# Even experts' second projection in three rounded-part products with the weights stationary, and GpSimd's descriptor scratch halved

### Which function is being tuned?

```python
logits = x @ router_w + router_b                     # top 2 of 8 experts, softmax of the two
h = jnp.einsum('eti,eih->eth', einp2, w_c_fc) + b_c_fc     # 128 -> 512
g = jnp.einsum('eti,eih->eth', einp2, w_gate) + b_gate     # 128 -> 512
o = jnp.einsum('eth,eho->eto', jax.nn.silu(h * g), w_c_proj) + b_c_proj   # 512 -> 128
# each token: sum of its two experts' rows, times its shares, then a layer norm
```

### What does the change do?

The second projection of experts 0, 2, 4 and 6 is done in three rounded-part products for each chunk, with the weights stationary and the 308 slots as columns. Its weights are split in the head into `proj_hi` (ScalarE) and `proj_lo` (VectorE). ScalarE applies silu twice to each pair of chunks, once into the rounded `hidden_hi` and once in place, and VectorE subtracts to get `hidden_lo`, which lies in the memory of `prod`'s first half. The output has features as rows; ScalarE copies it with the bias and TensorE turns it back in three transposes, from which VectorE copies the rows. The odd experts keep the old form, with one `hidden` buffer in place of two. The scratch for GpSimd's DMA descriptors is set to 8192.

```diff
+SPLIT = E // 2
+
+assert SPLIT * HC * P <= 2 * HC * COLS
...
                ("k", 1, 3), ("r", 1, 3), ("high", 7, 0), ("high", 7, 1), ("added", 1, 2), ("added", 1, 3),
+               ("proj_high", 0, 0), ("proj_high", 1, 0), ("proj_high", 2, 0), ("proj_high", 3, 0),
                ("slots", 0, 0), ("slots", 0, 1), ("slots", 0, 2)]
...
-               ("low", 7, 1), ("stats", 2, 0), ("stats", 2, 1), ("slots", 0, 0), ("slots", 0, 1),
+               ("low", 7, 1), ("proj_low", 0, 0), ("proj_low", 1, 0), ("proj_low", 2, 0), ("proj_low", 3, 0),
+               ("stats", 2, 0), ("stats", 2, 1), ("slots", 0, 0), ("slots", 0, 1),
                ("slots", 0, 2)]
...
-PIECES_LAST = {1: tuple(range(6)), 2: tuple(range(6, 12))}
+CHUNKS = {1: (0, 1), 2: (2, 3)}
...
-        proj_sb = sb("proj_sb", [P, E, HC, P])
+        proj_sb = sb("proj_sb", [P, SPLIT, HC, P])
+        proj_hi = sb("proj_hi", [P, SPLIT, HC, P], F32R)
+        proj_lo = sb("proj_lo", [P, SPLIT, HC, P], F32R)
...
-        hidden = sb("hidden", [P, 2, HC, SLOTS])
+        prod_at = nc.sbuf_base - 2 * HC * COLS * 4
+        hidden_lo = nc.alloc_sbuf_tensor_at("hidden_lo", [P, HC, COLS], F32R, offset=prod_at)
+        proj_raw = nc.alloc_sbuf_tensor_at("proj_raw", [P, SPLIT, HC, P], F32, offset=prod_at)
+        hidden_hi = sb("hidden_hi", [P, HC, COLS], F32R)
+        hidden = sb("hidden", [P, HC, SLOTS])
...
-        spread = [proj_sb[:, e:e + 2, :, :].rearrange("p e c d -> p (e c d)") for e in (0, 2)]
+        spread = [proj_sb[:, 0:2, :, :].rearrange("p e c d -> p (e c d)"),
+                  x_rows[:, 0, :, :].rearrange("p j d -> p (j d)")]
...
                         if e or later(b):
                             pe.wait_ge(o_copied, nth(b, E, e))
-                        else:
-                            pe.wait_ge(proj_in, 16 * E)
-                            pe.wait_ge(x_added, step(1, 3))
+                        if e == 1 and not later(b):
+                            pe.wait_ge(proj_in, 16 * SPLIT)
                     if piece == 2 * PARTS:
                         pe.wait_ge(hidden_made, nth(b, 2 * E, 2 * e + 2))
                     mm = nc.tensor.matmul(ps_o[0:PART, P * part:P * part + P],
-                                          hidden[:, e % 2, c, PART * part:PART * part + PART], proj_sb[:, e, c, :],
+                                          hidden[:, c, PART * part:PART * part + PART], proj_sb[:, e // 2, c, :],
                                           start=(piece == 0), stop=(c == HC - 1), skip_group_check=True)
                     if piece == HC * PARTS - 1:
                         mm.then_inc(o_made, 1)
+
+            def project_split(b, e, chunks):
+
+                for c in chunks:
+                    if c == 0 and (e or later(b)):
+                        pe.wait_ge(o_copied, nth(b, E, e))
+                    elif c == 0:
+                        pe.wait_ge(proj_low_made, SPLIT)
+                        pe.wait_ge(x_added, step(1, 3))
+                    if c % 2 == 0:
+                        pe.wait_ge(hidden_low_made, nth(b, 2 * SPLIT, e + c // 2 + 1))
+                    flat = ps_o[:, 0:COLS]
+                    nc.tensor.matmul(flat, proj_hi[:, e // 2, c, :], hidden_hi[:, c, :], start=(c == 0), stop=False)
+                    nc.tensor.matmul(flat, proj_lo[:, e // 2, c, :], hidden_hi[:, c, :], start=False, stop=False)
+                    mm = nc.tensor.matmul(flat, proj_hi[:, e // 2, c, :], hidden_lo[:, c, :],
+                                          start=False, stop=(c == HC - 1))
+                    if c == HC - 1:
+                        mm.then_inc(o_flat_made, 1)
+
+            def turn_back(b, e):
+
+                pe.wait_ge(o_flat_copied, nth(b, SPLIT, e // 2 + 1))
+                for part in range(PARTS):
+                    mm = nc.tensor.transpose(ps_o[0:PART, P * part:P * part + P],
+                                             o_turned[:, PART * part:PART * part + PART], ident[:, :])
+                mm.then_inc(o_made, 1)
...
-                    if e > 0:
-                        project(b, e - 1, (PIECES[b + 2 < B] if nth(b, E, e) + 1 < B * E else PIECES_LAST).get(j, ()))
+                    if e > 0 and e % 2 == 0:
+                        project(b, e - 1, PIECES[b + 2 < B].get(j, ()))
+                    if e % 2:
+                        project_split(b, e - 1, CHUNKS.get(j, ()))
+                    if e % 2 and j == 3:
+                        turn_back(b, e - 1)
...
-                nc.scalar.activation(hidden[:, e % 2, 2 * i:2 * i + 2, 0:COLS], prod[:, e % 2, 2 * i:2 * i + 2, :],
-                                     ACT.Silu).then_inc(hidden_made, 1)
+                made = prod[:, e % 2, 2 * i:2 * i + 2, :]
+                if e % 2:
+                    nc.scalar.activation(hidden[:, 2 * i:2 * i + 2, 0:COLS], made, ACT.Silu).then_inc(hidden_made, 1)
+                else:
+                    nc.scalar.activation(hidden_hi[:, 2 * i:2 * i + 2, :], made, ACT.Silu)
+                    nc.scalar.activation(made, made, ACT.Silu).then_inc(hidden_made, 1)
+
+            def proj_high_of(i, _):
+
+                act.wait_ge(proj_raw_in, 16 * SPLIT)
+                nc.scalar.activation(proj_hi[:, i, :, :], proj_raw[:, i, :, :], ACT.Copy).then_inc(proj_high, 1)
+
+            def copy_flat(b, e):
+
+                act.wait_ge(o_flat_made, nth(b, SPLIT, e // 2 + 1))
+                nc.scalar.activation(o_turned[:, 0:COLS], ps_o[:, 0:COLS], ACT.Identity,
+                                     bias=bprojT_sb[:, e // 2:e // 2 + 1]).then_inc(o_flat_copied, 1)
+
+            stages["proj_high"] = proj_high_of
...
+                    if e % 2 and j == 3:
+                        copy_flat(b, e - 1)
                     gate_copy(b, e, j)
...
+            def proj_low_of(i, _):
+
+                dve.wait_ge(proj_high, i + 1)
+                nc.vector.tensor_tensor(proj_lo[:, i, :, :], proj_raw[:, i, :, :],
+                                        proj_hi[:, i, :, :].bitcast(F32), ALU.subtract).then_inc(proj_low_made, 1)
...
+            def hidden_low(b, e, i):
+
+                dve.wait_ge(hidden_made, nth(b, 2 * E, 2 * e + i + 1))
+                chunks = slice(2 * i, 2 * i + 2)
+                nc.vector.tensor_tensor(hidden_lo[:, chunks, :], prod[:, 0, chunks, :],
+                                        hidden_hi[:, chunks, :].bitcast(F32), ALU.subtract)\
+                  .then_inc(hidden_low_made, 1)
...
-                nc.vector.tensor_tensor(o_sb[0:PART, c % OUT_RING, :, :],
-                                        ps_o[0:PART, 0:PARTS * P].rearrange("p (i d) -> p i d", d=P),
-                                        bproj_sb[0:PART, e:e + 1, :].to_broadcast([PART, PARTS, P]), ALU.add)\
-                  .then_inc(o_copied, 1)
+                made = ps_o[0:PART, 0:PARTS * P].rearrange("p (i d) -> p i d", d=P)
+                if e % 2:
+                    nc.vector.tensor_tensor(o_sb[0:PART, c % OUT_RING, :, :], made,
+                                            bproj_sb[0:PART, e // 2:e // 2 + 1, :].to_broadcast([PART, PARTS, P]), ALU.add)\
+                      .then_inc(o_copied, 1)
+                else:
+                    nc.vector.tensor_copy(o_sb[0:PART, c % OUT_RING, :, :], made).then_inc(o_copied, 1)
...
                     product(b, e, j)
+                    if j == 3 and e % 2 == 0:
+                        hidden_low(b, e, 0)
+                    if j == 1 and e % 2:
+                        hidden_low(b, e - 1, 1)
...
-    nc = bacc.Bacc("TRN2", target_bir_lowering=False, num_devices=1)
+    nc = bacc.Bacc("TRN2", target_bir_lowering=False, num_devices=1, dynamic_dma_scratch_size=8192)
```

More of the change, by code:

```diff
@@ L232, in time_mix_moe @@
         gate_lo = sb("gate_lo", [P, E, H], F32R)
-        proj_sb = sb("proj_sb", [P, E, HC, P])
+        proj_sb = sb("proj_sb", [P, SPLIT, HC, P])
+        proj_hi = sb("proj_hi", [P, SPLIT, HC, P], F32R)
+        proj_lo = sb("proj_lo", [P, SPLIT, HC, P], F32R)
         bfc_sb = sb("bfc_sb", [P, E, HC])
         bgate_sb = sb("bgate_sb", [P, E, HC])
-        bproj_sb = sb("bproj_sb", [P, E, P])
+        bproj_sb = sb("bproj_sb", [P, SPLIT, P])
+        bprojT_sb = sb("bprojT_sb", [P, SPLIT])
         x_in = sb("x_in", [P, 2, TILES, P])
@@ L272, in time_mix_moe @@
         prod = sb("prod", [P, 2, HC, COLS])
-        hidden = sb("hidden", [P, 2, HC, SLOTS])
+        prod_at = nc.sbuf_base - 2 * HC * COLS * 4
[3 more added lines that the diff above has]
+        hidden = sb("hidden", [P, HC, SLOTS])
+        o_turned = sb("o_turned", [P, SLOTS])
         o_sb = sb("o_sb", [PART + E, OUT_RING, PARTS, P])
@@ L398, in time_mix_moe @@
         hidden_made = sem("hidden_made")
+        hidden_low_made = sem("hidden_low_made")
+        proj_raw_in = sem("proj_raw_in")
+        proj_high = sem("proj_high")
+        proj_low_made = sem("proj_low_made")
+        o_flat_made = sem("o_flat_made")
+        o_flat_copied = sem("o_flat_copied")
```

(21 more changed lines are left out.)

### Where does the old version spend its time?

How to read it: one execution, slowest core, us unless ns; L and a number is a source line. 1 busy time by engine, 2 the same in 40 slices (tenths; PEclk the granted TensorE clock), 3 DMA queues, 4 the chain that set the end, 5 groups by cost and what they waited for, 6 DMA issues and landing times.

```text
span 360.4 us, 7203 instructions
## 1 busy us (share of the span) xinstructions
PE 325.2 (90%) x2338; PEld 285.0 (79%) x2338; DVE 269.6 (75%) x893; ACT 165.4 (46%) x302; POOL 192.1 (53%) x204
## 2 busy tenths in 40 slices
PE   6969894959999999999999999999999899988980
PEld 2646553549978879999788799999999799978880
DVE  6699889697866878978787788987545788576436
ACT  1634534526554543655545446545555454554200
POOL 4064248760054553224454765846777446877852
PEclk9999897898999999999999999999999999999997
DMA  7948933342003124311111544213139312111152
GB/s 196 237 68 155 256 110 116 103 112 55 20 30 99 32 60 113 79 38 47 36 41 32 184 133 115 68 35 106 60 98 213 72 29 70 32 43 42 47 165 74
DMA packets 61246, 32.60 MB, mean 90 GB/s; under 512 B 15995, under 2 KB 58823, under 8 KB 61210
## 3 DMA queue, kind: packets, MB, share of 16 engines
q1 hardware_dynamic: 55322, 23.43, 26.8%
q0 software_dynamic: 4256, 7.94, 7.8%
q10 hardware_dynamic: 1632, 0.79, 0.8%
HBM read 19.01 MB, written 13.69 MB: 91 GB/s over the span
## 4 chain that ended last, share of the span: by engine, by line
PE 58%; DVE 15%; issue 10%; POOL 7%; DMA 6%; ACT 3%; DVEq 0%; POOLq 0%; SPq 0%; ACTq 0%
PE ps_o L795 18%; POOL slot_rows L1508 4%; DVE prod L1311 3%; PE bank L639 3%; PE bank L649 2%; PE pair0g L778 2%; PE bank L756 2%; PE bank L651 2%; PE ps_o L592 2%; PE pair1g L778 2%; PE pair0g L780 2%; PE pair0g L779 2%; PE bank L619 2%; DMA slot_in<-slot_rows 2%; PE pair0h L778 2%
## 5 line engine op out<-in xcount | busy, mean ns | idle before, releaser
L795 PE MATMUL ps_o<-proj_sb,hidden 128*104 128x128 f32 x768 | 96.4, 273 | 1.1 <-DVE o_sb L1323 1.0
L1508 POOL DMA_INDIRECT slot_rows<-x_rows,row_to x64 | 72.0, 1125 | 42.7 <-DVE prod L1311 24.8
L795 PEld LDWEIGHTS ps_o<-proj_sb,hidden 128*104 128x104 f32 x768 | 90.0, 170 | 2.7 <-ACT hidden L991 1.3
L1560 POOL DMA_INDIRECT picked<-expert_rows,row_from x48 | 50.1, 1045 | 35.3 <-DVE prod L1311 22.7
L984 ACT ACTIVATE gate_s<-pair0g,bgate_sb 128x308 f32<-128x308 f32 x64 | 33.1, 517 | 72.7 <-PE pair0g L780 71.2
L1311 DVE SCALAR_TENSOR_TENSOR prod<-pair1h,bfc_sb,gate_s 128x308 f32<-128x308 f32 x64 | 34.2, 535 | 22.7 <-ACT gate_s L984 22.5
L991 ACT ACTIVATE hidden<-prod 128x616 f32<-128x616 f32 x64 | 45.5, 711 | 9.5 <-DVE prod L1311 9.5
L1311 DVE SCALAR_TENSOR_TENSOR prod<-pair0h,bfc_sb,gate_s 128x308 f32<-128x308 f32 x64 | 34.2, 534 | 14.7 <-ACT gate_s L984 13.8
L1484 POOL TENSOR_TENSOR rstd<-shifted,power 128x4 f32<-128x4 f32 x24 | 25.2, 1055 | 37.1 <-DVE shifted L1080 36.8
L984 ACT ACTIVATE gate_s<-pair1g,bgate_sb 128x308 f32<-128x308 f32 x64 | 32.9, 515 | 24.2 <-PE pair1g L780 23.7
L778 PE MATMUL pair1g<-slotT_hi,gate_hi 128*128 128x308 f32 x64 | 25.9, 405 | 3.4 <-DVE prod L1311 3.2
(11 more groups left out here) (233 smaller groups left out, 743.3 us busy)
## 6 DMA issues: line engine op xcount, KB each, us to landing
slot_in<-slot_rows SPq DMA_DIRECT2D x20, 260.0 KB, 3.6
expert_rows<-o_sb SPq DMA_DIRECT2D x24, 156.0 KB
x_in<-in_L_attn_h SPq DMA_DIRECT2D x4, 512.0 KB, 5.5
x_rows<-in_L_ffn_w_gate SPq DMA_DIRECT2D x8, 256.0 KB, 4.1
x_rows<-in_L_ffn_w_c_fc SPq DMA_DIRECT2D x8, 256.0 KB, 4.3
proj_sb<-in_L_ffn_w_c_proj SPq DMA_DIRECT2D x8, 256.0 KB, 5.3
out<-picked SPq DMA_DIRECT2D x12, 128.0 KB, 3.0
slot_rows<-slot_in SPq DMA_DIRECT2D x5, 260.0 KB, 7.0
```

Of the source, the lines that this page charges most:

```text
L795: mm = nc.tensor.matmul(ps_o[0:PART, P * part:P * part + P], hidden[:, e % 2, c, PART * part:PART * part + PART], proj_sb[:, e, c, :], sta ...
L1508: nc.gpsimd.indirect_dma_start(out=slot_rows, out_offset=bass.IndirectOffsetOnAxis(ap=row_to[:, c:c + 1], axis=0), in_=x_rows[:, b, c // K ...
L1560: nc.gpsimd.indirect_dma_start(out=picked[:, j, k, :], out_offset=None, in_=expert_rows[b % 2], in_offset=bass.IndirectOffsetOnAxis(ap=row ...
```

### How fast was the old version?

| what | value |
| --- | --- |
| time, median of 3 runs | 362.22 us |
| the profiled execution's span | 360.4 us |
| PE busy | 325.2 us (90%) |
| DVE busy | 269.6 us (75%) |
| ACT busy | 165.4 us (46%) |
| POOL busy | 192.1 us (53%) |
| chain that ended last | PE 58%, DVE 15%, issue 10%, POOL 7%, DMA 6%, ACT 3% |

### Did it help?

Change in run time: +5.6%.

The kernel after the change takes 382.72 us (median of 4 runs, 381.18 to 384.30), against 361.92 us before (median of 4, one run more than ahead of the change; 361.24 to 362.65): the ratio is 1.0559, 95% interval [1.0522, 1.0596] (the two medians divide to 1.0575, inside it). It is 20.8 us slower, outside the stated range of 358 to 376 us. The profiled execution spans 379.8 us, 19.4 us more than the one before.

The account below looks back on a forecast made before the run. TensorE was taken to set the pace in the periods: 362.2 - 8 (shorter expert work) + 13 (waits) + 2.7 (head) + 0.8 (tail) = 370.7 us, less where mixing hides the wait; likeliest 368 us, range 358 to 376.

Parts of the forecast that it names:

- The chain that the forecast priced for each even expert: Second silu 0.71 us, later gate copy and product, subtraction about 0.75 us: `hidden_low` some 3.4 us after `hidden_pair` began.
- TensorE's work for an even expert gets 0.5 us shorter.: Rounded-part products and three transposes replace plain products at each even expert: about 0.5 us less, 8 us over 16.
- The subtraction comes about 0.8 us too late for the third chunk, at every even expert.: TensorE is at the third chunk after 2.6 us, `hidden_low` some 3.4 us: 0.8 us or more idle per even expert.
- the 13 us: TensorE's predicted idle time in all, from waiting 0.8 us or more for `hidden_low` at each even expert.
- The forecast's 23 us for the added subtractions: VectorE's predicted added time for subtractions, said to spend again what time mix work fills of TensorE's wait.
- "Time mix work may fill a part of it.": Mixing may hide part of TensorE's 13 us wait for `hidden_low`; the sum of 370.7 us was taken as 368.
- The head gets 2.7 us longer.: In the head, four VectorE subtractions of 0.68 us stand ahead of the first `slotT_lo`: 2.7 us later.
- The tail gets 0.8 us longer.: At the end the last `product` waits for the turned output: about 0.8 us.
- The halved descriptor scratch changes nothing.: The halved scratch for DMA descriptors was expected to change nothing.

### Why was the prediction wrong where it missed?

The forecast was 368 us (358 to 376) with 0.68 for slower; measured were 382.72 us. The direction was right, the size was not: 20.8 us in place of 5.8 us. The chain that the forecast priced for each even expert was there in the periods without time mix work; what failed is the step that let time mix work shorten the waits, where it made them longer.

**The main cause of the slowdown** is that the new form ties TensorE more tightly to VectorE's one ordered queue, in two ways that add to each other. The chunks of an even expert stand at the second and third point of the next expert also in the two periods that carry time mix work, where the plain pieces had stood at the third and fourth; moving them back there, with all work kept, returned 10.8 us. And each pair of chunks waits for a subtraction of 0.79 us on VectorE; with the subtraction left out, and nothing else, 12.5 us came back. With both edits together the kernel took 364.69 us: 18.0 of the 20.8 us were gone.

Point by point:

- *TensorE's work for an even expert gets 0.5 us shorter.* The size holds, but it shows only where nothing waits: the fourth expert of the last sequence took 6.04 us before, 6.30 us after, and 5.46 us with the subtraction left out. Over the whole kernel TensorE's busy time did not fall (325.2 and 326.9 us); longer stretches at half clock, and products that last 0.41 us in place of 0.30 behind each gap, are the likely reason. With the chunks later and the subtraction left out it fell by 6.0 us in the four periods, where the forecast had 8 us. The Trainium skill, "FP8 and Floating Point Precision", section "TensorE Precision Notes", says that true float32 takes four passes through the array; the trace comes near it, with 0.20 us for a plain product of 128 columns (3.7 cycles a column at 2.4 GHz) against 0.14 us for a rounded-part one of 308 (1.1 cycles).
- *The subtraction comes about 0.8 us too late for the third chunk, at every even expert.* The chain is right where no time mix runs: at the fourth expert of the last sequence the subtraction was done 3.25 us after the pair of products had begun (forecast 3.4) and TensorE was there after 2.56 us (forecast 2.6); leaving the subtraction out gave 0.84 us back (6.30 us less 5.46 us), a net loss of 0.26 us beside the forecast's 0.3 us. It is not so at every even expert: of the 13 us, 5.3 us were found as waits for it, seven times, 2.3 us of them in the last two periods. That the kernel without the subtraction took 12.5 us less is near the 13 us by luck: by the traces 7.6 us of it came in the mixing periods, whose waits for the subtraction had come to 2.9 us, and 4.0 us in the last two. (The forecast's 23 us for the added subtractions should be 24 us by its own 0.75 us each; measured were 25.3 us.)
- *"Time mix work may fill a part of it."* This step failed. The forecast took 2.7 us off its sum of 370.7 us for filling, where the mixing periods lost 14.5 of the 19.4 us in the trace (6.0 and 8.5 us, against 1.8 and 0.7 us in the two periods without mixing). What it left out is the earlier place of the chunks, plain in the diff (points 2 and 3 for all sequences, where the old table had points 3 and 4 while mixing goes on). It follows that TensorE asks for the last copy out while a mixing step of 2 to 3 us stands ahead of it in VectorE's queue: 3.6 us of waits in the mixing periods, one of them of 1.79 us with about 3.5 us at half the clock behind it. It follows too that TensorE has no product work after the fourth point's pair. There VectorE needs 3.03 us from one product to the next (120.14 to 123.17 us after the change, 3.04 us before it), which TensorE had partly filled with 1.2 us of plain products; now it waits 0.27 and 1.02 us. Such waits for a product came to 6.3 us in the mixing periods, and to 2.1 us with the chunks one point later.
- *The head gets 2.7 us longer.* It got 1.7 us longer, and the first expert 1.5 us, since the clock stayed at its lower level until about 89 us, where it had risen by 84 us before. With VectorE's four subtractions of the projection weights left out the kernel took 380.28 us, 2.4 us less, and the clock had risen by 84 us again.
- *The tail gets 0.8 us longer.* It got 0.7 us longer, from the last gate copy to the end.
- *The halved descriptor scratch changes nothing.* Alone it measured 361.5 us, ratio 0.9935 [0.9881, 0.9990]: no cost.

With VectorE copying the odd expert's output out earlier, and nothing else changed, the waits of the chunks for that copy were gone and the kernel took 380.48 us, 2.2 us less. By the trace the mixing periods were 4.3 us shorter and the last two 2.4 us longer, there behind two DMAs. So that one wait is a part of the loss, and most of the 14.5 us is TensorE arriving too early at VectorE's queue at other places. The Trainium skill, "PSUM — Partial Sum Buffer", section "Engine vs sequencer instructions", says that VectorE's and ScalarE's queues are strictly first in, first out; the trace agrees: the copy out that TensorE waited 1.79 us for started at 190.59 us, behind the scan step of 188.65 us that stood ahead of it in the program.

What stays open: of the 2.6 us by which the kernel with both edits (chunks later, no subtraction) still lies above the one before, the head, the first expert and the tail hold more than that in the trace (1.4, 1.5 and 1.0 us), and the last period gives 2.6 us back; the growth at the first expert of sequences 1 and 2 (1.7 us each, 0.1 us in sequence 3) was read as the late copy out and ScalarE's double silu, but no run took these away alone. A part of it comes with the edit itself: without it these two experts took 8.71 and 8.44 us, with it 9.11 and 9.32 us.

### What carries over to other kernels?

When a product is moved to a form that needs help from other engines, price it by when each helper's result is there in its queue, not by the busy time saved: 0.5 us for each even expert was real, and was lost to a chain of a second silu, a delayed gate copy and a subtraction. Compare the schedule tables of the old and new form for each kind of period; work taken from the point where it filled another engine's lag can leave a wait there. If taking one wait away returns little while its rows vanish, compare the stages before giving up the theory: the time may have gone to the next wait on the same queue, or to a DMA in another stage.

### What did the runs show of the hardware?

The granted clock fell in several places that the waits of one engine don't foretell. After a wait of TensorE of 1.79 us it was at half for some 3.5 us (192 to 195 us of the kernel after). With the copy out earlier it fell at 348 us, after a wait of 1.85 us, but stayed at the full level after one of 2.03 us at 155 us. With the chunks later it fell at 166 to 171 us, where the longest wait of TensorE in the 15 us before was 1.13 us, and again at 242 to 246 us. Under the first of these two falls the second expert of sequence 1 took 9.31 us, and that of sequence 0, with the clock at its full level, 7.74 us. A small change of placement thus moved a loss of some 1.6 us from one period to another, which blurs comparisons of single periods. What sets off these falls the runs don't tell.
